# GpSimd's four table spreads in the first attention, placed elsewhere in each group

### What is the reference?

```python
xn = layernorm(h)
Q, K, V = (split_heads(xn @ W + b) for W, b in ((Wq, bq), (Wk, bk), (Wv, bv)))   # 8 heads of 16
scaled = (einsum('bhqd,bhkd->bhqk', Q, K) + causal_mask) / sqrt(16)
probs = softmax(scaled)
h = h + merge(einsum('bhqk,bhkd->bhqd', probs, V)) @ Wo + bo
```

### What does the change do?

In each group GpSimd now runs `split_tables` and the first two `spread_table` at the head, ahead of `norm_scale`; the third spread stands between the output bias and the third `divide`, and the fourth stays behind the fourth `divide`. No spread stands between the first and the second `divide`, nor between the third and the fourth. The instructions and their number are the same.

```diff
             def attention(g, more):
+
+                split_tables(g)
+                spread_table(g, 0)
+                spread_table(g, 1)
                 if more:
                     norm_scale(g + 3)
-                split_tables(g)
                 divide(g, 0)
-                spread_table(g, 0)
                 divide(g, 1)
                 if more:
                     add_output_bias(g + 1)
-                spread_table(g, 1)
+                spread_table(g, 2)
                 divide(g, 2)
-                spread_table(g, 2)
                 divide(g, 3)
                 spread_table(g, 3)
```

### What does the profiler show before the change?

One profiled execution on the slowest core, in us unless ns is written; L12 is line 12 of the kernel. 1 busy time (PEld: TensorE's weight loads), 2 busy tenths in 40 slices (PEclk: granted clock), 3 DMA queues, 4 the chain that ended last, 5 costly groups with the idle time before them and its releaser, 6 DMA issues. The chain is left out here.

```text
span 1221.2 us, 26717 instructions
## 1 busy us (share of the span) xinstructions
PE 863.2 (71%) x8367; PEld 675.5 (55%) x8367; DVE 696.8 (57%) x1599; ACT 472.4 (39%) x1032; POOL 608.1 (50%) x925
## 2 busy tenths in 40 slices
PE   5898998998976734999538986153356677677661
PEld 5777777776754523999525553020245555555540
DVE  1555465555455475666347775857455666666652
ACT  0333333333333222444213332440146666666651
POOL 2567567567566126777377761510314444444321
PEclk9989899989886555999868787555555555555555
DMA  7422323323300500333621110020288888888865
GB/s 260 151 87 110 118 84 114 118 79 118 115 3 1 192 1 20 92 95 93 163 81 32 35 27 2 0 71 0 67 174 202 207 205 208 208 209 209 203 161 155
DMA packets 94033, 136.46 MB, mean 112 GB/s; under 512 B 12561, under 2 KB 80705, under 8 KB 85153
## 3 DMA queue, kind: packets, MB, share of 16 engines
q1 hardware_dynamic: 69840, 78.13, 20.8%
q10 hardware_dynamic: 15248, 39.52, 13.4%
q0 software_dynamic: 8896, 18.24, 6.3%
HBM read 117.56 MB, written 18.22 MB: 111 GB/s over the span
## 5 line engine op out<-in xcount | busy, mean ns | idle before, releaser
L499 PE MATMUL pa_tokens<-pa_w_patch,pa_x 128*128 128x128 f32 x1216 | 178.4, 293 | 12.4 <-DMA pa_x<-in_x_tail 12.4
L499 PEld LDWEIGHTS pa_tokens<-pa_w_patch,pa_x 128*128 128x128 f32 x1216 | 154.7, 200 | 26.0 <-issue 22.4
L2022 POOL DMA_INDIRECT y_rows<-bl_y,sp_to_row x66 | 67.4, 1021 | 173.4 <-ACTq L2145 134.5
L2118 ACT COPY bl_table<-tables 128x768 bf16 x132 | 99.9, 828 | 47.8 <-PE bl_ps_looked_up L2239 27.0
L282 POOL TENSOR_TENSOR tables<-pa_tables_parts,unit_mask 128x256 bf16 (+1 forms) x192 | 113.7, 618 | 0.0
L1003 POOL DMA_INDIRECT ex_xring<-xn_rows,ex_from_row x80 | 85.3, 1066 | 28.6 <-issue 23.8
L2229 PE MATMUL bl_ps_y<-bl_wu,bl_hsT 128*64 128x128 f32 x264 | 37.0, 433 | 76.1 <-ACT bl_hsT L2132 76.1
L2068 DVE TENSOR_REDUCE bl_looked<-bl_ps_looked_up 128x128 f32<-128x384 f32 x132 | 72.8, 556 | 29.0 <-PE bl_ps_looked_up L2239 28.1
L1222 POOL DMA_INDIRECT at_got<-picked_y,dest_row x66 | 69.2, 1049 | 35.3 <-issue 18.3
L2062 DVE TENSOR_SCALAR bl_hot<-bl_cells,bl_grid 128x2048 bf16<-128x2048 bf16 x66 | 46.7, 750 | 61.0 <-DMA bl_cells<-cells 57.6
L2239 PEld LDWEIGHTS bl_ps_looked_up<-bl_table,bl_hot 128*64 128x64 bf16 x2112 | 61.3, 155 | 34.9 <-issue 21.4
(11 more groups left out here) (353 smaller groups left out, 1987.3 us busy)
## 6 DMA issues: line engine op xcount, KB each, us to landing
pa_x<-in_x SPq DMA_DIRECT2D x32, 1152.0 KB, 4.9
bl_cells<-cells ACTq DMA_DIRECT2D x33, 1024.0 KB, 7.7
bl_wu<-in_spline_wu SPq DMA_DIRECT2D x132, 65.0 KB
bl_wd<-in_spline_wd SPq DMA_DIRECT2D x132, 64.0 KB
picked_y<-ex_yring SPq DMA_DIRECT2D x40, 128.0 KB, 2.2
at_wd<-in_wd_sums SPq DMA_DIRECT2D x1, 4096.0 KB, 13.8
ex_w_all<-in_expert_w SPq DMA_DIRECT2D x1, 3600.0 KB, 13.3
xn_rows<-ex_xn SPq DMA_DIRECT2D x3, 704.0 KB, 7.2
```

What stands on the lines that cost most here:

```text
L499: mm = nc.tensor.matmul(ps_tok[:, t * D:(t + 1) * D], x_patch[t][:, c, :], w_patch[:, c, :], start=(c == 0), stop=(c == PC - 1))
L2022: pool.indirect_dma_start(out=y_rows, out_offset=bass.IndirectOffsetOnAxis(ap=to_row[:, c:c + 1], axis=0), in_=y[z][:, pair, :], in_offset ...
L2118: nc.scalar.copy(table[b][z][:].rearrange("p q n c -> p (q n c)"), tables[:, ts[b]].rearrange("p q n c u -> p (q n c u)")).then_inc(s_tab, 1)
```

### How fast was the old version?

| | before |
|---|---|
| time, median of 3 runs (lowest to highest) | 1222.32 us (1222.27 to 1223.74) |
| the profiled execution: time | 1223.33 us |
| the profiled execution: span | 1221.2 us |
| mean granted TensorE clock over the span | 0.716 |
| PE busy over the span | 863.2 us (71%) |
| DVE busy | 696.8 us (57%) |
| POOL busy | 608.1 us (50%) |
| ACT busy | 472.4 us (39%) |

### What was predicted before the run?

In the first attention no engine is full; the order of work between PE, DVE, ACT and POOL sets a group's length, about 22 us. 1222.3 less 15.5 gives 1206.8, taken as 1207 us, range 1199 to 1216 us.

### What happened to the run time?

Change in run time: -2.6%.

| | before | after |
|---|---|---|
| time, median (lowest to highest), four runs each | 1223.03 us (1222.27 to 1224.26) | 1192.40 us (1190.60 to 1193.71) |
| ratio after to before, 95% interval | | 0.9744 (0.9726 to 0.9763) |
| the profiled execution: time, span | 1223.33, 1221.2 us | 1192.03, 1189.9 us |

A forecast was written before the change was run, and what follows sets the result against it.

The forecast's parts named there:

- The fourth division waits behind the spread, TensorE waits for the division, and that lengthens the group by 0.97 us: End of a first-attention group: the 1.77 us spread delays the fourth division; PE's 0.97 us wait lengthens the group.
- Some tenths for the free first two divisions: Between first and second division: taking out the spread there gains at most some tenths, as PE has patch work.
- The longer head delays the norm's scale, but that is absorbed: Head of a group: norm's scale comes 0.9 us later, but the first division needs only some 2.3 us behind it.
- 16 groups of 0.97 us are 15.5 us: First attention: each of 16 groups saves 0.97 us, 15.5 us in all, taken off 1222.3 us.

### Why was the prediction wrong?

The time fell by 30.6 us, from 1223.0 to 1192.4 us, where 15.5 us had been forecast and 1199 to 1216 us given as the range. The first attention goes through 16 groups of images, of which the first fourteen are alike. The main cause is one spread (the writing of one spline table) of 1.77 us on GpSimd between the third and the fourth division of each group, for which TensorE waited 0.96 us: with that spread alone moved behind the fourth division, the old order kept otherwise, the kernel took 1193.1 us. The wait cost twice: by its own length, and by a lower clock of TensorE behind it.

- "The fourth division waits behind the spread, TensorE waits for the division, and that lengthens the group by 0.97 us": right. Groups at full clock went from 21.86 to 20.80 us, 1.06 us each, 14.8 us in the first fourteen.
- "Some tenths for the free first two divisions": about right, 0.15 us a group: with the third spread alone moved, groups at full clock took 20.95 us, with the whole change 20.80 us; with one spread put back between the third and fourth division of the new order, they took 21.70 us, 0.16 us less than before.
- "The longer head delays the norm's scale, but that is absorbed": right. The scale comes at once behind the spreads, and the first division still waits 1.18 us for VectorE.
- "16 groups of 0.97 us are 15.5 us" is the step that failed. It took every group at the length of one at full clock. Before, nine of the first fourteen groups were 1.5 to 3.1 us longer, because TensorE's granted clock fell from 2.4 to 1.2 GHz at their fourth transposes or up to 2 us behind. This second term of the sum, 17.3 us before and 3.2 us after, was left out: 14.1 us. That the wait brings it is shown by the old order with the wait filled with matmuls whose result nobody reads: none of the fourteen groups ran at the lower clock, with the fourth division as late as ever; the 17.3 us were gone, and the fourteen took 14.2 us less, since the extra matmuls cost 3.1 us. The same matmuls where TensorE was busy left six groups at the lower clock.
- The sum's factor of 16 is a little too high as well: in the last two groups the wait was only 0.3 us, and the fifteenth, 23.92 us before, took 24.07 us after. This is small beside the clock.
- The sign could be seen before. On the timeline of before from 250 to 290 us, the group whose end the prediction was read from has its fourth transposes in 0.65 us; it is one of the five at full clock. The group ahead of it, in the same stretch, shows the line below: the same eight transposes behind the same wait take 1.09 us.

```profile
258.32 1.09 PE L542 MATMUL pa_m<-ident,pa_probs 66*66 66x66 f32 x8 [0.96 <-POOL pa_probs L265]
```

- In the profiled executions the span fell by 31.3 us, 29.0 of them in the fourteen groups. The other 2 us net come from outside these fourteen groups: the second attention took 3.1 us less, and about 1 us of that was lost at the start and the end of the first. Its code is the same in all six kernels and its length went from 128.3 to 131.4 us among them, so this is not put down to the change.

The Trainium skill, page "TensorE: Matmul & The Clock Gate", Part 1, says of the clock that "the default state is throttled, and activity releases the throttle". The runs agree: with the wait filled the granted clock of the fourteen groups was 1.00, with the wait it was 0.94. Open stays why five groups of before with the same wait kept the clock; from 98 to 100 us, in one of them, TensorE was busy for 1.04 of 2 us and the clock stayed at 1.00. The waits do not tell these from the nine: 0.96 to 0.97 us ahead of the fourth transposes in all fourteen, and 0.45 to 0.79 us ahead of the third in both kinds. Open too is the one group after the change that fell to 1.2 GHz without a wait ahead of its fourth transposes, with one of 0.89 us ahead of the third.

### What carries over to other kernels?

A wait of TensorE can have two prices: its own length, and the time that the work behind it takes when the granted clock falls. Before summing a wait over equal groups, list the lengths of the groups and their granted clock: unequal groups (21.86 and 23.3 to 25 us here) say that a second term is there. On an engine that runs in order, put work that nobody needs soon behind the last step of a group that another engine waits for; here one such move gave the whole gain (1193.1 us against 1192.4 us), and the rest of the reordering no more that could be measured in the kernel's time.

### What did the runs show of the hardware?

- Half clock can follow waits of less than 1 us. In one group of before TensorE waited 0.45 us ahead of the third and 0.96 us ahead of the fourth transposes; then the granted clock was 0.50 from 74 to 80 us, with TensorE busy nearly all the time.
- GpSimd's spreads in the head slow one step of VectorE. The product of residual and position (line 353 before, 354 after; two inputs in SBUF) took a mean of 0.43 us before, with GpSimd idle, and 0.72 us after (0.85 us at most), with the spreads beside it. The rows of VectorE between 55 and 325 us, before and then after:

```profile
L353 DVE TENSOR_TENSOR resid<-resid,pa_pos 128x256 f32 x12 | 5.1, 426 | 3.8 <-issue 3.8
```

```profile
L354 DVE TENSOR_TENSOR resid<-resid,pa_pos 128x256 f32 x13 | 9.3, 718 | 4.1 <-issue 4.1
```

The Trainium skill, page "GPSIMD Engine Reference", section 1, names such contention with VectorE instructions that have two inputs in SBUF; the rows agree. No group is seen to be longer for it: at full clock they took 20.80 us, against 20.95 us with the third spread alone moved.
